# Tables side by side in 128 rows, ids ordered by block and group, a third wide look-up, and a new order of small work in an interaction kernel

### What does this kernel compute?

```python
e = jnp.stack([tbl_0[ids[:, 0]], ..., tbl_39[ids[:, 39]]], axis=1)   # (2048, 40, 32)
t = jnp.einsum('bpe,pef->bpf', e[:, idx_i, :], W)                    # 780 pairs, W is (780, 32, 32)
p = jnp.einsum('bpf,bpf->bp', t, e[:, idx_j, :])
h = p @ dense_w + dense_b                                            # (2048, 16)
z = (h - mu) * jax.lax.rsqrt(var + LN_EPS) * gamma + beta
h = jnp.concatenate([z, dense_ctx], axis=1)                          # (2048, 32)
h = jnp.maximum(h @ W_top1 + b_top1, 0.0)                            # 512
h = jnp.maximum(h @ W_top2 + b_top2, 0.0)                            # 256
y = h @ W_top3                                                       # (2048, 1)
```

### Which lines change?

- The small tables come as one array with 128 rows (3 of them padding) and the four tables of a group side by side, so a group is one DMA rather than four. The small ids come ordered by block and group, so a group's ids are one contiguous row.
- In the startup stage the first DMA on SyncE's queue is that of the first ids, VectorE makes their f16 copy and converts half of the first spread ids, ScalarE makes the last chunk of each of the first three one-hot matrices, and its work is reordered.
- Group 5 is looked up in block 3 too, in place of a gather and a turn there: 25 gathered groups, not 26.
- The last two rounds of each pair of groups use other units, and the mixed windows they need take 4 DMAs of 64 partitions rather than 6. TensorE now reads a mixed window too, so it waits for it.
- All tables of rounds are new. One-hot chunks made by VectorE between the rounds: 23 before, 13 after. The split of a table is a subtraction on VectorE and a copy on ScalarE, as before.

```diff
-WIDE_BLOCKS = (0, 1)
+WIDE_BLOCKS = (0, 1, 3)
...
-    return [((a, x), (a, b), (a, x), (a, b)), ((b, y), (b, y), (b, b), (a, a))]
+    return [((a, b), (a, x), (a, x), (a, b)), ((b, y), (x, b), (y, y), (a, a))]
...
+FIRST_BY_ACT = {(0, k): (CHUNKS - 1,) for k in range(HOT_GROUPS)}
...
-EQUALS = [
-    by_dve(0, WIDE_GROUP, (3, 4, 5, 7, 8)) + by_dve(1, 0, (18,)) +
-    by_dve(1, 1, (27,)) + by_dve(1, 2, (39,)),
-    by_dve(1, WIDE_GROUP, (1, 2, 3, 4, 5)) + by_dve(2, 0, (11, 12)) + by_dve(2, 1, (17, 19, 20, 21)) +
-    by_dve(2, 2, (43, 45)),
-    by_dve(3, 0, (4, 6)),
-    []]
+EQUALS = [
+    at_rounds(0, WIDE_GROUP, (2, 4, 6), (1, 3, 7)) + at_rounds(1, 0, (9,), (2,)) + at_rounds(1, 1, (22, 25), (3, 5)) +
+    at_rounds(1, 2, (33,), (1,)),
+    at_rounds(1, WIDE_GROUP, (2, 3), (5, 8)) + at_rounds(2, 0, (6, 8), (0, 2)) + at_rounds(2, 1, (14,), (2,)) +
+    at_rounds(2, 2, (39,), (2,)),
+    [],
     []]
...
+    {1: (2, 4), 4: (2, 5), 12: (2, 6), 22: (2, 7), 29: (2, 8), 38: (2, 9), 48: (3, 3)},
+    {4: (3, 4), 9: (3, 6), 19: (3, 7), 23: (3, 8), 35: (3, 9)}]
...
+    {**spread_out(3, WIDE_GROUP, {
+         0: 3, 1: 2, 2: 1, 3: 2, 4: 4, 5: 5, 6: 1, 7: 1, 8: 3, 9: 3, 10: 5})}]
...
             def load_hot_tables(k):
-                n = chunks(k)
-                for f in range(GROUP):
-                    table = wide_tables[f] if k == WIDE_GROUP else hot_tables[GROUP * k + f]
-                    sp.dma_start(stage(k)[:, f * n * E:(f + 1) * n * E], table.rearrange("(p c) e -> p (c e)", c=n)
-                                 ).then_inc(hot_tables_in[table_no(k)], 16)
+                rows = wide_rows if k == WIDE_GROUP else hot_rows[:, k, :]
+                sp.dma_start(stage(k), rows).then_inc(hot_tables_in[table_no(k)], 16)
...
+            sp.dma_start(first_ids[:, :], hot_ids[0:HOT_GROUPS, :].rearrange("r (f n) -> (r f) n", n=BS)).then_inc(first_ids_in, 16)
             sp.dma_start(selector[:, :, :], select).then_inc(select_in, 16)
+            load_hot_tables(0)
             sp.dma_start(vectors_sb[:, :], vectors).then_inc(vectors_in, 16)
-            load_hot_tables(0)
             load_hot_tables(1)
-            load_weights(0)
             load_hot_tables(2)
             load_hot_tables(WIDE_GROUP)
+            load_weights(0)
...
+            store_hot_ids()
+            convert(0)
+            split_high(0)
+            split_high(1)
+            convert(1)
+            split_middle(0)
+            act.wait_ge(vectors_in, 16)
+            square_ids(0, CHUNKS - 1)
+            one_minus_square(0, CHUNKS - 1)
+            split_middle(1)
+            split_high(2)
...
+            square_ids(1, CHUNKS - 1)
+            one_minus_square(1, CHUNKS - 1)
             split_middle(2)
             evacuate_hot(0, 0)
             convert(2)
+            split_high(WIDE_GROUP)
+            square_ids(2, CHUNKS - 1)
+            one_minus_square(2, CHUNKS - 1)
             evacuate_hot(0, 1)
...
+            prepare_first_ids()
+            convert_half()
+            dve.wait_ge(half_converted, 1)
             dve.wait_ge(vectors_in, 16)
             compare_first(0, 0, 2)
             split_rest(0)
             compare_first(0, 2, 4)
+            split_rest(1)
             split_low(0)
-            compare_first(0, 4, 6)
-            split_rest(1)
-            compare_first(0, 6, CHUNKS)
+            compare_first(0, 4, CHUNKS)
```

More of the change, by code:

```diff
@@ L40 @@
 SMALL = HOT + WIDE
+LOOKED_UP_GROUPS = len(SMALL) // GROUP
 LARGE = tuple(f for f in range(FIELDS) if f not in SMALL)
@@ L54 @@
 MIX_PLACES = 4
+MIX_COPIES = 4
 def mixed(pair, which):
@@ L99, in table_no, with at_rounds, spread_out @@
     return HOT_GROUPS if k == WIDE_GROUP else k
-ACT_MADE = {(0, WIDE_GROUP): (0, 2, 4, 6, 8), (1, 0): range(7), (1, 1): range(7), (1, 2): range(7),
-            (1, WIDE_GROUP): (0, 1, 2, 3, 4), (2, 0): range(6), (2, 1): (0, 1, 2, 4), (2, 2): range(6),
-            (3, 0): range(6), (3, 1): range(8), (3, 2): range(8)}
-def act_made(b, k):
-    return ACT_MADE.get((b, k), ())
[L111 to L114, removed]
+def at_rounds(b, k, places, made):
+    return [(i, (b, k, c)) for i, c in zip(places, made, strict=True)]
+FIRST_UNITS = 18
+def spread_out(b, k, sizes, first=0):
+    at, places = first, {}
+    for i, size in sizes.items():
+        places[i] = (b, k, at, at + size)
         at += size
@@ L117, in spread_out @@
     return places
[L120 to L134, removed]
-BITES = [
[L136 to L143, removed]
@@ L144 @@
-SQUARES = [
[L145 to L151, removed]
-    []]
@@ L153 @@
-EQUALS = [
-    by_dve(0, WIDE_GROUP, (3, 4, 5, 7, 8)) + by_dve(1, 0, (18,)) +
-    by_dve(1, 1, (27,)) + by_dve(1, 2, (39,)),
-    by_dve(1, WIDE_GROUP, (1, 2, 3, 4, 5)) + by_dve(2, 0, (11, 12)) + by_dve(2, 1, (17, 19, 20, 21)) +
-    by_dve(2, 2, (43, 45)),
-    by_dve(3, 0, (4, 6)),
-    []]
-TURNS_AFTER = [{6: (0, 4), 15: (0, 6), 21: (0, 7), 29: (0, 8), 37: (0, 9), 47: (1, 3)}] + [
-    {i: (b, g) for i, g in {5: 4, 10: 5, 16: 6, 22: 7, 30: 8, 38: 9}.items() if not (g == WIDE_GROUP and b in WIDE_BLOCKS)}
-    for b in range(1, BLOCKS)]
@@ L164 @@
-for b in range(1, BLOCKS - 1):
-    TURNS_AFTER[b][47] = (b + 1, 3)
+BITES = [
+    {**spread_out(0, 2, {
+         0: 4, 2: 2}, FIRST_UNITS),
+     **spread_out(0, WIDE_GROUP, {
+         3: 6, 5: 5, 6: 4, 7: 6, 8: 3, 9: 4, 10: 2}),
+     **spread_out(1, 0, {
+         12: 1, 13: 3, 14: 3, 15: 1, 16: 1, 18: 1, 19: 1, 20: 1, 21: 3, 22: 5, 23: 4}),
+     **spread_out(1, 1, {
+         24: 3, 25: 2, 26: 2, 27: 1, 28: 1, 29: 4, 30: 3, 31: 1, 32: 2, 33: 3, 34: 2}),
+     **spread_out(1, 2, {
+         35: 2, 36: 3, 37: 4, 38: 1, 39: 1, 40: 1, 41: 1, 42: 1, 43: 1, 45: 1, 47: 2, 48: 6})},
+    {**spread_out(1, WIDE_GROUP, {
+         0: 2, 1: 3, 2: 4, 3: 4, 4: 4, 5: 2, 6: 6, 7: 5}),
+     **spread_out(2, 0, {
+         8: 4, 9: 2, 10: 2, 11: 3, 12: 2, 13: 4, 14: 5, 15: 2}),
+     **spread_out(2, 1, {
+         18: 1, 19: 3, 20: 3, 21: 3, 22: 2, 23: 4, 24: 3, 25: 2, 26: 3}),
+     **spread_out(2, 2, {
+         40: 1, 41: 1, 42: 2, 43: 4, 44: 6, 45: 2, 46: 2, 47: 3, 48: 3})},
+    {**spread_out(3, 0, {
+         0: 1, 1: 5, 2: 2, 3: 3, 4: 4, 5: 1, 6: 2, 7: 1, 8: 3, 9: 2}),
+     **spread_out(3, 1, {
+         13: 4, 14: 6, 15: 2, 17: 1, 18: 1, 19: 1, 20: 1, 21: 3, 22: 2, 23: 2, 24: 1}),
+     **spread_out(3, 2, {
+         39: 2, 40: 2, 41: 3, 42: 3, 43: 2, 44: 2, 45: 2, 46: 1, 47: 1, 48: 6})},
+    {**spread_out(3, WIDE_GROUP, {
+         0: 3, 1: 2, 2: 1, 3: 2, 4: 4, 5: 5, 6: 1, 7: 1, 8: 3, 9: 3, 10: 5})}]
@@ new lines @@
+FIRST_BY_ACT = {(0, k): (CHUNKS - 1,) for k in range(HOT_GROUPS)}
+SQUARES = [
+    at_rounds(0, WIDE_GROUP, (0, 1, 1, 2, 2, 4, 6), (0, 2, 4, 5, 6, 8, 9)) +
+    at_rounds(1, 0, (7, 14, 16, 18, 19, 19, 21), (0, 1, 3, 4, 5, 6, 7)) +
+    at_rounds(1, 1, (21, 22, 22, 23, 25, 25), (0, 1, 2, 4, 6, 7)) +
+    at_rounds(1, 2, (25, 28, 30, 35, 36, 36, 38), (0, 2, 3, 4, 5, 6, 7)) +
+    at_rounds(1, WIDE_GROUP, (39, 39, 41, 42, 46), (0, 1, 2, 3, 4)),
+    at_rounds(1, WIDE_GROUP, (0, 0, 2), (6, 7, 9)) + at_rounds(2, 0, (2, 4, 6, 9, 9, 9), (1, 3, 4, 5, 6, 7)) +
+    at_rounds(2, 1, (11, 14, 18, 18, 18, 20, 22), (0, 1, 3, 4, 5, 6, 7)) +
+    at_rounds(2, 2, (29, 30, 36, 36, 36, 38, 41), (0, 1, 3, 4, 5, 6, 7)) +
+    at_rounds(3, 0, (43, 44, 45, 45), (0, 1, 2, 3)),
+    at_rounds(3, 0, (0, 3, 5, 6), (4, 5, 6, 7)) +
+    at_rounds(3, 1, (6, 7, 9, 11, 15, 18, 21, 21), (0, 1, 2, 3, 4, 5, 6, 7)) +
+    at_rounds(3, 2, (26, 29, 31, 31, 33, 35, 38, 43), (0, 1, 2, 3, 4, 5, 6, 7)) +
+    at_rounds(3, WIDE_GROUP, (44, 45, 47, 47), (0, 1, 2, 3)),
+    at_rounds(3, WIDE_GROUP, (0, 3, 3, 4, 4, 6), (4, 5, 6, 7, 8, 9))]
@@ new lines @@
+EQUALS = [
[4 more added lines that the diff above has]
+    [],
+    []]
+ACT_MADE = {**FIRST_BY_ACT, **{(b, k): [c for events in SQUARES for _, (b2, k2, c) in events if (b2, k2) == (b, k)]
+            for events in SQUARES for _, (b, k, _) in events}}
@@ L166, with act_made @@
+def act_made(b, k):
+    return ACT_MADE.get((b, k), ())
+TURNS_AFTER = [
[4 rows of a table added]
 WIDE_REST_AFTER, WIDE_MIDDLE_AFTER, WIDE_LOW_AFTER = 0, 1, 2
@@ L169 @@
     {},
[12 rows of a table removed]
-NORM_AFTER = [None, 23, 14, 7]
-IDS_AFTER = [{1: 5, 2: 6, 3: 7, 4: 8}, {1: 9, 2: 10, 3: 11, 4: 12}, {1: 13}, {}]
[11 rows of a table added]
+NORM_AFTER = [None, 24, 14, 14]
+IDS_AFTER = [{1: 5, 2: 6, 3: 7, 4: 8}, {1: 9, 2: 10, 3: 11, 4: 12}, {1: 13, 3: 14}, {}]
 LATER_ROWS_AFTER = 8
@@ L242, in pair_first_used, with pair_first_moved @@
     return [n for n in range(len(PAIRED)) if FIRST_ROUND[mixed(n, 0)] == i]
+def pair_first_moved(i):
+    return [n for n in range(len(PAIRED)) if min(j for j, units in enumerate(ROUNDS) for u in units if u[0] >= GROUPS
+                                                 and (u[0] - GROUPS) // MIX_WINDOWS == n) == i]
 def columns(*widths):
@@ L256, with interaction_tower @@
 VECTOR_COLS = sum(width for _, width in VECTORS.values())
```

(117 more changed lines are left out.)

### What did one profiled run look like?

One profiled execution on the slowest core, in us unless ns is written; L12 is line 12 of the kernel. 1 busy time (PEld: TensorE's weight loads), 2 busy tenths in 40 slices (PEclk: granted clock), 3 DMA queues, 4 the chain that ended last, 5 costly groups with the idle time before them and its releaser, 6 DMA issues.

```text
span 585.9 us, 12077 instructions
## 1 busy us (share of the span) xinstructions
PE 568.2 (97%) x5100; PEld 172.9 (30%) x5100; DVE 533.2 (91%) x551; ACT 315.1 (54%) x222; POOL 398.1 (68%) x421
## 2 busy tenths in 40 slices
PE   2989999999999999999999999999999999999997
PEld 0423323223223233322232333322223233223232
DVE  3999999999999999988999999988999999999972
ACT  4569399999958962159666985149801110000002
POOL 6777777777777777777777777777777777770000
PEclk9999999999999999999999999999999999999999
DMA  5788313122320320300231220200312010200100
GB/s 131 189 227 238 69 32 77 24 51 49 86 50 18 83 51 14 86 13 14 52 87 51 50 50 14 51 15 15 76 24 50 14 49 15 52 14 2 37 1 1
DMA packets 31493, 32.57 MB, mean 56 GB/s; under 512 B 9512, under 2 KB 25352, under 8 KB 31440
## 3 DMA queue, kind: packets, MB, share of 16 engines
q1 hardware_dynamic: 17352, 24.37, 15.5%
q0 software_dynamic: 13312, 6.84, 7.0%
q10 hardware_dynamic: 776, 0.60, 0.5%
HBM read 21.21 MB, written 0.07 MB: 36 GB/s over the span
## 4 chain that ended last, share of the span: by engine, by line
PE 90%; DVE 7%; DMA 1%; issue 1%; ACT 0%; SPq 0%; DVEq 0%
PE t_ps L884 38%; PE h_ps L897 31%; PE misc_ps L868 12%; DVE products L735 5%; PE misc_ps L921 4%; PE misc_ps L951 1%; DMA products<-in_tbl 1%; PE t_ps L921 1%; PE t_ps L868 1%; PE misc_ps L933 0%; PE misc_ps L916 0%; DVE one_hot L712 0%; PE t_ps L904 0%; DVE windows L742 0%; DVE products L697 0%
## 5 line engine op out<-in xcount | busy, mean ns | idle before, releaser
L735 DVE TENSOR_TENSOR products<-t_ps,windows 128x1024 f32<-128x1024 f32 x400 | 467.0, 1214 | 28.0 <-PE t_ps L884 25.3
L534 POOL DMA_INDIRECT x_rows<-in_cold_rows,ids_sb x416 | 397.5, 956 | 126.8 <-issue 126.5
L884 PE MATMUL t_ps<-windows,w_sb 32*128 32x512 f32 x1600 | 264.5, 641 | 1.4 <-DVE products L735 1.4
L897 PE MATMUL h_ps<-products,dw_sb 128*16 128x512 f32 x1600 | 211.0, 599 | 0.4 <-DVE products L735 0.4
L571 ACT ACTIVATE one_hot<-hot_ids_h,vectors_sb 125x2048 bf16<-125x2048 f16 x69 | 137.2, 1988 | 4.7 <-PE misc_ps L868 4.7
L577 ACT ACTIVATE one_hot<-one_hot 125x2048 bf16<-125x2048 bf16 x69 | 131.7, 1909 | 2.5 <-ACT h_sb L610 0.6
L884 PEld LDWEIGHTS t_ps<-windows,w_sb 32*128 32x128 f32 x1600 | 88.6, 183 | 110.2 <-issue 58.8
L868 PE MATMUL misc_ps<-one_hot,hot_parts 125*32 125x512 bf16 x1056 | 77.2, 392 | 4.7 <-DVE hot_parts L702 4.1
L897 PEld LDWEIGHTS h_ps<-products,dw_sb 128*16 128x16 f32 x1600 | 26.2, 94 | 152.8 <-issue 92.2
L868 PEld LDWEIGHTS misc_ps<-one_hot,hot_parts 125*32 125x32 bf16 x1056 | 30.8, 100 | 73.1 <-issue 56.9
L586 ACT ACTIVATE windows<-misc_ps 128x512 f32<-128x512 f32 x13 | 7.7, 593 | 73.6 <-PE misc_ps L868 73.5
(11 more groups left out here) (49 smaller groups left out, 92.4 us busy)
## 6 DMA issues: line engine op xcount, KB each, us to landing
x_rows<-in_cold_rows,ids_sb POOLq DMA_INDIRECT x416
hot_ids_h<-hot_ids_dram SPq DMA_DIRECT2D x11, 512.0 KB
windows<-windows SPq DMA_DIRECT2D x40, 128.0 KB
windows<-windows SPq DMA_DIRECT2D x80, 64.0 KB
products<-in_tbl SPq DMA_DIRECT2D x12, 125.0 KB
w_sb<-in_w_rows SPq DMA_DIRECT2D x1, 896.0 KB
dw_sb<-in_dw SPq DMA_DIRECT2D x4, 216.0 KB, 4.9
w_sb<-in_w_rows SPq DMA_DIRECT2D x1, 832.0 KB, 8.2
```

Source lines behind the costliest of these rows:

```text
L534: pool.indirect_dma_start(x_rows[:, g - HOT_GROUPS, t, :], None, cold_rows[:, :], bass.IndirectOffsetOnAxis(ap=rows_sb[:, b, g - HOT_GROUP ...
L735: dve.tensor_tensor(products[:, m % RING, :, :], t_ps[:, m % SLOTS, :, :], factor, ALU.mult).then_inc(multiplied, 1)
L884: last = pe.matmul(t_ps[:, m % SLOTS, at, :], w_sb[s * E:(s + 1) * E, i * P:(i + 1) * P], window(b, ROUNDS[i][s][0])[s * E:(s + 1) * E, :] ...
L897: last = pe.matmul(h_ps[QUAD * s:QUAD * s + D, :], dw_sb[:, GROUP * i + s, :], products[:, m % RING, in_slot(b, i, s // 2).index(s), :], s ...
```

### How fast was the old version?

| | |
|---|---|
| time, median of 3 | 587.71 (587.65 to 588.25) |
| profiled execution: its time, its span | 587.74, 585.9 |
| TensorE matmul busy | 568.2 (97%) |
| VectorE busy | 533.2 (91%) |
| GpSimd busy | 398.1 (68%) |
| ScalarE busy | 315.1 (54%) |
| granted TensorE clock, mean | 0.997 |
| chain that ended last | PE 90%, DVE 7%, DMA 1%, issue 1% |

### Did it help?

New time over old: 0.9986, so close to no change.

The kernel after takes 587.24 (median of 20, 586.49 to 588.45), the kernel before 587.90 (587.37 to 589.01) beside it. The ratio is 0.9986 with a 95% interval of 0.998 to 0.9992: faster by 0.14%, some 0.8 us, where 11 were forecast.

A forecast was written before the change was run, and what follows sets the result against it. The prediction took VectorE to pace the rounds: 587.7 less 9.7 (chunks), 0.9 (transposes) and 2.5 (startup), plus 1.5 (TensorE waits), gave 576.1, taken as 576.5 us, 8 times in 10 between 570 and 583.

The forecast's parts named there:

- blocks 0 to 2 were to give 9.7: One-hot compares between rounds: ten chunks fewer on VectorE, at 0.97 us a chunk, give 9.7 us back.
- block 3 was to take 0.6 more: Block 3: 1.5 us of waits from TensorE's added look-up, against 0.9 us back for one turned group less.
- the startup was to give 2.5: Startup: first compares from 9.10 to about 7.3, three compares fewer save 2.1 us; only 2.5 us counted in all.
- VectorE paces all rounds: All rounds: VectorE sets the pace and TensorE's fullness hides slack, so what leaves VectorE leaves the time, barring new TensorE waits.
- The size of what left VectorE, 10.6: Between rounds: 9.7 us from ten chunks fewer and 0.9 us from two transposes fewer on VectorE.
- The third wide look-up: Block 3: 30 more units on TensorE, about 6.7 us over eleven rounds, of which 1.5 us comes through as waits.
- 0.9 back for the turn: Block 3: one turned group less spares VectorE two transposes, 0.86 us, taken as 0.9.
- ScalarE's added steps: Startup: ScalarE makes three chunks ahead of its third conversion at 25.52, needed by group 2's compares; so only 2.5 us counted.
- GpSimd's gathers are off the path: Gathers: GpSimd loses 16 of 416, about 20 us off its end, which isn't the path.
- moving group 5's turn in block 2 forward: Block 2: VectorE's turn after round 4, near the gather's arrival, adds 5 us together with mixed-window waits; slower end about 590.
- Two more dangers: Slower end, about 590 us: TensorE waits for mixed windows; ScalarE, full in block 0, holds up one-hot chunks, making VectorE wait.

### Why was the prediction wrong?

The main cause: the rounds are paced by VectorE and TensorE in turn, not by VectorE alone, so time taken from VectorE came out only in part (4.20 of 7.24 in blocks 0 to 2), and work put on TensorE in block 3 made VectorE wait and cost more than was allowed (block 3 took 4.03 more, with VectorE's work in it unchanged). The measured times show it. In the kernel before, with VectorE's compares between the rounds cut short, 10.4 us of its busy time in blocks 0 to 2 gave 5.35. With one of the three table parts left out of the look-ups between rounds, about 20.5 us of TensorE's work (an estimate from 96 such matmuls in 5.36) gave 5.46. With both cuts those blocks gave 17.1, more than the 10.8 of the two. By the forecast's own parts: blocks 0 to 2 were to give 9.7 and gave 4.20, block 3 was to take 0.6 more and took 4.03 more, and the startup was to give 2.5 and gave 0.14.

Point by point, for a forecast of 576.5 and a result of 587.24 against 587.90:

- The forecast held that VectorE paces all rounds, so that what leaves VectorE leaves the time. This step failed. It was read from a quiet stretch late in block 3, 22 products back to back in 25.14, where TensorE had no look-ups. Blocks 0 to 2 have 282 look-up units (by the tables of rounds) between their rounds, and there stand 23.0 of the 28.0 that VectorE's products waited in the kernel before. With the change its busy time there fell by 7.24 and the time by 4.20; the idle time of VectorE took the other 3.04. Its waits for TensorE from 35 to 444, before and after:

```profile
DVE products L735 <- PE t_ps L884: 23.0, 57, 0.8
...
DVE products L767 <- PE t_ps L931: 27.1, 66, 1.4
```

- The size of what left VectorE, 10.6, was too large as well. A compare of 125x1024 is recorded with 0.48 but the next instruction starts 0.39 after it, and a transpose of 0.43 is followed after 0.36. Twenty halves (a chunk is made in two compares of 125x1024) and two transposes are then about 20 x 0.39 + 2 x 0.36 = 8.5, an estimate from these places. The timeline of after:

```profile
41.21 0.48 DVE L745 TENSOR_SCALAR one_hot<-hot_ids_h,vectors_sb 125x1024 bf16<-125x1024 f16 x1
41.60 2.35 DVE L767 TENSOR_TENSOR products<-t_ps,windows 128x1024 f32<-128x1024 f32 x2
...
53.83 0.43 DVE L774 STREAM_TRANSPOSE windows<-x_rows 128x256 f32<-128x256 f32 x1
54.19 0.44 DVE L745 TENSOR_SCALAR one_hot<-hot_ids_h,vectors_sb 125x1024 bf16<-125x1024 f16 x1
```

- The third wide look-up was put at 1.5 of its 6.7, with 0.9 back for the turn. With it taken out of after again, and the gather and turn back, block 3 took 2.86 less, so that is its price net of the turn, where the forecast had 0.6.
- The MLP's new places in block 3 were not priced at all. They cost 1.07 net: with them put back too, block 3 went from 124.78 to 123.71. The last ten rounds had been the only ones with nothing beside the products (22.90); with MLP matmuls in them they took 24.83.
- The startup was to give 2.5 and gave 0.14. The early ids worked: the first compare starts 2.1 earlier. The forecast named ScalarE's added steps as a danger and still counted most of the gain. With the three chunks given back to VectorE its first product starts at 32.32, not 35.28, and the kernel takes 585.42. So the 2.5, counted from fewer compares on VectorE, was lost to ScalarE, whose split copies and third conversion came later and set the startup's end.
- GpSimd's gathers are off the path in after's block 3, as forecast, and moving group 5's turn in block 2 forward, a danger I had named, shows no wait: the transposes of after wait 0.0 in all. But the slack is thin: with both engines' work cut, a transpose waited 4.40 for its gather.
- Two more dangers were named. No wait for the DMA of a mixed window stands in the trace of after, for TensorE or for VectorE, and the look-ups' weight loads wait 0.9 in all for chunks of ScalarE. The new units of the last rounds of each pair, with their four DMAs rather than six, were not tried by themselves.

In spans: -0.14 startup, -4.20 blocks 0 to 2, +4.03 block 3, 0.0 tail, together -0.3, against 585.9 to 585.6.

That the pace changes hands is seen in one place of the kernel before, in block 1:

```profile
188.48 0.44 DVE L712 TENSOR_SCALAR one_hot<-hot_ids_h,vectors_sb 125x1024 bf16<-125x1024 f16 x1
188.84 4.61 DVE L735 TENSOR_TENSOR products<-t_ps,windows 128x1024 f32<-128x1024 f32 x4
194.07 2.36 DVE L735 TENSOR_TENSOR products<-t_ps,windows 128x1024 f32<-128x1024 f32 x2 [0.62 <-PE t_ps L884]
```

From 175.38 to 193.45 VectorE, with compares and transposes beside its products, never waits; in the next rounds, with nothing beside them, it waits 0.62, 0.32 and 0.35 for TensorE. What such a wait comes from is seen in block 1 of after, at its rounds 44 and 45:

```profile
288.41 1.05 PE L913 MATMUL misc_ps<-one_hot,hot_parts 125*32 125x512 bf16 x16
...
289.39 1.14 PE L931 MATMUL t_ps<-windows,w_sb 32*128 32x512 f32 x8
...
290.63 2.35 DVE L767 TENSOR_TENSOR products<-t_ps,windows 128x1024 f32<-128x1024 f32 x2 [0.59 <-PE t_ps L931]
291.33 1.48 PE L913 MATMUL misc_ps<-one_hot,hot_parts 125*32 125x512 bf16 x24
...
292.74 1.14 PE L931 MATMUL t_ps<-windows,w_sb 32*128 32x512 f32 x8
...
293.98 2.35 DVE L767 TENSOR_TENSOR products<-t_ps,windows 128x1024 f32<-128x1024 f32 x2 [1.00 <-PE t_ps L931]
```

In the program's order a bite of 16 or 24 look-up matmuls (4 or 6 units) stands ahead of the next round's product matmuls, and the trace shows these start only as the look-ups end. VectorE waits 0.59 and 1.00 for them. By this reading a compare that leaves VectorE in such a round is worth nothing. Whether the new sizes and places of the bites in blocks 0 to 2, apart from all else, help or harm was not tried; block by block they can't be told from the compares that moved with them.

The page "Perfetto Trace Analysis" of the Trainium skill, section "Identifying the Most-Contended Engine", says that matmul busy time is no good measure of how close TensorE is to its limit, while occupancy is a fair one for VectorE. The trace agrees on the first: TensorE's row stayed full when a third of the look-up matmuls between rounds was left out. VectorE's 91% was true as well, but as a price for VectorE's work it misled: a microsecond cut from it in blocks 0 to 2 was worth 0.51. The page's section "Optimization Strategy" speaks of kernels whose most-contended engine changes over time; the two cuts, worth more together than apart, agree with such a change here, from round to round.

### What carries over to other kernels?

Where two in-order engines feed each other through a few buffers, price a saving by stretches and by what the other engine does in the same rounds. A quiet stretch with one pace says nothing of the busy ones. Cut each engine's side work by itself and then both: single gains of 5.4 and 5.5 with 17.1 together show that joint changes pay more than their parts. Then look for the next pace: here some 6 of the 17.1 were lost again in block 3, where VectorE came to wait for gathers. And work moved to an engine whose busy share is low (ScalarE, 54%) can still stand in the chain of a stage, as it did in the startup; ask what waits behind it in its queue.
